# The feed-forward layers' attention: scores formed once in fp32 blocks of 64x64, turned probabilities, four equal steps per tile

## The edit

The scores are formed once, in fp32, as blocks of 64 queries by 128 keys: each of the 16 matmuls of a unit uses 64 rows (one head of a pair) and 64 output partitions (one window) of the array, and neighbours differ in rows, in output partitions or in both; the two heads go to different PSUM banks. Queries are no longer normalised; their norm is the scale, and the maximum times the norm the bias, of the exponential, which becomes eight activations of 128x128 per unit. Keys are normalised by GpSimd. The probabilities are turned on TensorE (eight fp32 transposes of 128x128 per unit) and copied to SBUF by ScalarE. The bf16 scores, the casts for them, the second scores with their masks, the diagonal and its matmuls are gone. The clip of the sums goes from VectorE to GpSimd. A turn of the loop is now four steps, each with a unit at every stage, and the feed-forward in pieces between them.

```diff
             def scores(n, b):
-                pe.wait_ge(rounded, n.cur(b))
-                for i in range(2):
-                    nc.tensor.matmul(pair(b)[:, i, :].rearrange("p (j n) -> p j n", j=2), m.ident_b[:, :],
-                                     m.mask_q[:, bass.ds(n.later, 1), :].broadcast_to([P, 2, 2 * P]),
+                pe.wait_ge(qk_evicted, n.cur(b))
+                for h2 in range(2):
+                    nc.tensor.matmul(pair(b)[:, h2, :].rearrange("p (j n) -> p j n", j=PAIRS), m.ident_b[:, :],
+                                     m.mask[:, bass.ds(n.later, 1), :].broadcast_to([P, PAIRS, P]),
                                      start=True, stop=False, skip_group_check=True)
                 for j in range(PAIRS):
-                    for w in range(2):
-                        o_ = (j % 2 * 2 + w) * P
-                        last = nc.tensor.matmul(
-                            pair(b)[:, j // 2, o_:o_ + P], q_rnd[b % 2][:, j, w, :, :].rearrange("p h i -> p (h i)"),
-                            k_rnd[b % 2][:, j, w:w + 2, :].rearrange("p a j -> p (a j)"),
-                            start=False, stop=True, skip_group_check=True)
+                    for h2 in range(2):
+                        for w in range(2):
+                            half = slice(FD * h2, FD * h2 + FD)
+                            last = nc.tensor.matmul(
+                                pair(b)[WIN * w:WIN * (w + 1), h2, j * P:(j + 1) * P],
+                                qkT[b][half, 0, j, WIN * (w + 1):WIN * (w + 2)],
+                                qkT[b][half, 1, j, WIN * w:WIN * (w + 2)],
+                                start=False, stop=True, skip_group_check=True)
                 last.then_inc(s_ready, 1)
-            def scores_turned(n, b):
-                pe.wait_ge(d_ready, n.cur(b))
-                for w in range(2):
-                    mask = m.mask_k[:, bass.ds(n.later, 1), :] if w == 0 else m.mask_k[:, 1:2, :]
-                    nc.tensor.matmul(pair(b)[:, w, :].rearrange("p (h i) -> p h i", h=FH), m.ident_b[:, :],
-                                     mask.broadcast_to([P, FH, WIN]),
-                                     start=True, stop=False, skip_group_check=True)
-                    nc.tensor.matmul(pair(b)[:, w, :], m.ones_b[:, :], diag[b % 2][:, w, :, :].rearrange("p j i -> p (j i)"),
-                                     start=False, stop=False, skip_group_check=True)
-                    for j in range(PAIRS):
-                        last = nc.tensor.matmul(
-                            pair(b)[:, w, j * P:(j + 1) * P], k_blk[b][:, j, w:w + 2, :].rearrange("p a j -> p (a j)"),
-                            q_pad[b][:, j, w, :, :].rearrange("p h i -> p (h i)"),
-                            start=False, stop=True, skip_group_check=True)
-                last.then_inc(st_ready, 1)
+            def turn_probs(n, b):
+                pe.wait_ge(p_ready, n.cur(b))
+                for h in range(FH):
+                    last = nc.tensor.transpose(pair(b)[:, h // 4, (h % 4) * P:(h % 4 + 1) * P],
+                                               rot[b][:, h * P:(h + 1) * P], m.ident[:, :])
+                last.then_inc(pt_ready, 1)
             def outputs(n, b):
-                pe.wait_ge(p_ready, n.cur(b))
+                pe.wait_ge(pt_evicted, n.cur(b))
                 pe.wait_ge(v_evicted, n.cur(b))
                 pe.wait_ge(vmix_done[b], n.copied() + 16)
                 pe.wait_ge(vprev_done[b], n.copied())
-                probs = rot[b][:, :].rearrange("p (w h i) -> p w h i", w=2, h=FH)
                 for h in range(FH):
                     for w in range(2):
                         last = nc.tensor.matmul(
                             pair(b)[WIN * w:WIN * (w + 1), h // 4, (h % 4) * (FD + 1):(h % 4 + 1) * (FD + 1)],
-                            probs[:, w, h, :], (v_cur if w else v_mix)[b][:, h, :], start=True, stop=True)
+                            probsT[b % 2][:, h, WIN * w:WIN * (w + 1)], (v_cur if w else v_mix)[b][:, h, :],
+                            start=True, stop=True)
                 last.then_inc(pv_ready, 1)
...
             def turn(n, f, x):
                 if n:
+                    project_qk(n, 3)
                     turn_qk(n, 1)
+                    turn_probs(n, 0)
                 if f:
+                    project_out(f, 0)
+                if n:
                     scores(n, 1)
+                    outputs(n, 0)
+                    project_v(n, 3)
+                if f:
+                    project_out(f, 1)
+                if n:
+                    turn_outputs(n, 0)
+                if x:
+                    project_qk(x, 0)
+                if n:
+                    turn_qk(n, 2)
                 if f:
                     centre(f)
                 if n:
+                    turn_probs(n, 1)
+                    scores(n, 2)
                 if f:
                     variance(f, n)
                 if n:
+                    outputs(n, 1)
+                if x:
+                    if f:
+                        pe.wait_ge(lv_ready, f.now())
+                    project_v(x, 0)
+                if n:
+                    turn_outputs(n, 1)
                 if f:
+                    if x:
+                        pe.wait_ge(v_evicted, x.cur(0))
                     gated(f, 0, n is None)
+                if x:
+                    project_qk(x, 1)
+                if n:
+                    turn_qk(n, 3)
+                    turn_probs(n, 2)
+                    scores(n, 3)
                 if f:
                     gated(f, 1, n is None)
                 if n:
+                    outputs(n, 2)
                 if f:
                     gated(f, 2, n is None)
+                if n:
+                    turn_outputs(n, 2)
+                if x:
+                    project_qk(x, 2)
+                    if f:
+                        pe.wait_ge(u_ready, f.chunk(CH - 1))
+                    project_v(x, 1)
+                    turn_qk(x, 0)
                 if f:
                     project_down(f, n is None)
+                if n:
+                    turn_probs(n, 3)
+                if x:
+                    scores(x, 0)
+                if n:
                     outputs(n, 3)
+                if x:
+                    project_v(x, 2)
+                if n:
                     turn_outputs(n, 3)
...
             def evict_qk(n, b):
                 if isinstance(n.it, int):
-                    act.wait_ge(zeroed, 2)
+                    act.wait_ge(zeroed, 1)
                 act.wait_ge(tr_ready, n.cur(b))
-                act.wait_ge(st_ready, n.prev(b))
+                act.wait_ge(s_ready, n.prev(b))
                 act.wait_ge(kprev_done[b], n.copied())
-                nc.scalar.activation(k_blk[b][:, :, 1:3, :], pair(b)[:, 1, :].rearrange("p (j w i) -> p j w i", j=PAIRS, w=2), ACT.Copy)
-                qt = pair(b)[:, 0, :].rearrange("p (j w i) -> p j w i", j=PAIRS, w=2)
-                nc.scalar.activation(q_pad[b][0:64, :, :, 0, :], qt[0:64], ACT.Copy)
-                nc.scalar.activation(q_pad[b][64:128, :, :, 1, :], qt[64:128], ACT.Copy).then_inc(qk_evicted, 1)
+                nc.scalar.activation(qkT[b][:, :, :, WIN:3 * WIN], pair(b).rearrange("p q (j i) -> p q j i", j=PAIRS),
+                                     ACT.Copy).then_inc(qk_evicted, 1)
+            def exponentials(n, b):
+                act.wait_ge(shift_ready, n.cur(b))
+                for h in range(FH):
+                    last = nc.scalar.activation(rot[b][:, h * P:(h + 1) * P], pair(b)[:, h % 2, (h // 2) * P:(h // 2 + 1) * P],
+                                                ACT.Exp, bias=shift[:, b, h:h + 1], scale=rnorm[:, b, h:h + 1])
+                last.then_inc(p_ready, 1)
+            def evict_probs(n, b):
+                act.wait_ge(pt_ready, n.cur(b))
+                act.wait_ge(pv_ready, n.cur(b) - 2)
+                nc.scalar.activation(probsT[b % 2][:, :, :].rearrange("p h t -> p (h t)"),
+                                     pair(b).rearrange("p a n -> p (a n)"), ACT.Copy).then_inc(pt_evicted, 1)
...
             def turn(n, f, x):
                 if not n:
                     nc.scalar.preload_act_table_set("natural_log_exp_and_others")
                 if n:
+                    squares(n, 3)
                     evict_qk(n, 1)
+                    evict_probs(n, 0)
+                    exponentials(n, 1)
+                    values(n, 3)
+                    norms(n, 3)
+                    evict_outputs(n, 0)
+                if x:
+                    squares(x, 0)
+                if n:
+                    evict_qk(n, 2)
                 if f:
                     square_centred(f)
                 if n:
+                    evict_probs(n, 1)
                 if f:
                     deviation(f)
                 if n:
+                    exponentials(n, 2)
+                if x:
+                    values(x, 0)
```

(200 more changed lines are left out.)

111 lines of the change are left out of this document (22 added, 89 removed).

## What the kernel has to compute

```python
        def local_attention(q, k, v):
            b, h, n, d = q.shape
            w = n // WINDOW
            bq = q.reshape(b, h, w, WINDOW, d) * QK_SCALE
            ...
            sim = jnp.einsum('bhwid,bhwjd->bhwij', bq, bk)
            ...
            sim = jnp.where(mask, -jnp.finfo(sim.dtype).max, sim)
            attn = jax.nn.softmax(sim, axis=-1)
            out = jnp.einsum('bhwij,bhwjd->bhwid', attn, bv)

        def _layer(x, wqkv, qs, ksc, wo, lg, lb, w1, b1, w2, b2):
            h = shift_token(x)
            qkv = h @ wqkv
            ...
            q = l2norm(q) * qs
            k = l2norm(k) * ksc
            q, k = rotary_xpos(q, k)
            o = local_attention(q, k, v)
            x = x + o @ wo
            h = shift_token(x)
            h = (h - mu) / jnp.sqrt(var + 1e-05) * lg + lb
            h = h @ w1 + b1
            a, g = jnp.split(h, 2, axis=-1)
            h = a * jax.nn.gelu(g, approximate=False)
            x = x + h @ w2 + b2
```

## The kernel as it stood

| | before |
|---|---|
| time, median of 3 runs (lowest to highest) | 2729.31 us (2728.47 to 2732.96) |
| the profiled execution: time, span | 2734.27 us, 2732.6 us |
| busy TensorE, VectorE, ScalarE, GpSimd, share of the span | 90%, 77%, 53%, 29% |
| busy TensorE, VectorE, ScalarE, GpSimd in 600 to 660 us (first FFN) | 54.04, 46.63, 28.31, 22.51 us of 60 |
| granted TensorE clock in 160 to 830 us | 0.99 of full speed |
| VectorE: normalise (L851), round queries (L857), mean of one | 1380 ns, 691 ns, 128 times each |
| GpSimd: spread the maximum (L986), add (L981), mean of one | 2361 ns, 2352 ns, 128 times each |
| ScalarE: exponential of 128x1024 (L750), smallest activation of 128x16 (L717) | 1017 ns, 218 ns |

### One profiled run, no edit

The page is one execution under the profiler, slowest core; times in us unless marked ns, Lnnn a source line. Parts: engine busy times, 40 slices in busy tenths (PEclk is TensorE's granted clock), DMA queues, the critical chain, the costliest instruction groups (busy, mean ns, idle before and its releaser), DMA issues. The chain is left out here.

```text
span 2732.6 us, 46204 instructions
## 1 busy us (share of the span) xinstructions
PE 2448.5 (90%) x15788; PEld 1242.6 (45%) x15788; DVE 2109.5 (77%) x3000; ACT 1440.6 (53%) x2053; POOL 797.6 (29%) x572
## 2 busy tenths in 40 slices
PE   4799889988999879999999999978889999998887
PEld 2555555555555532222222222235555555555554
DVE  3777777777878559998999899457777777778784
ACT  2455445544454443776767677745445544454543
POOL 3333333333323252121212121033333333324230
PEclk8999999999999987999999999989999999999998
DMA  5111111111111034121212111011111111111111
GB/s 125 39 42 29 37 29 41 29 38 29 36 31 33 11 106 67 29 50 28 51 29 49 29 49 26 1 33 36 37 29 41 29 37 29 41 30 32 32 31 31
DMA packets 155648, 104.61 MB, mean 38 GB/s; under 512 B 104230, under 2 KB 131152, under 8 KB 153232
## 3 DMA queue, kind: packets, MB, share of 16 engines
q1 hardware_dynamic: 120976, 72.52, 11.6%
q0 software_dynamic: 32656, 29.30, 4.9%
q10 hardware_dynamic: 1904, 1.31, 0.2%
HBM read 34.87 MB, written 8.65 MB: 16 GB/s over the span
## 5 line engine op out<-in xcount | busy, mean ns | idle before, releaser
L1474 DVE TENSOR_REDUCE att_neg_half<-psum 128x1 f32<-128x512 f32 x1024 | 654.8, 684 | 29.4 <-PE psum L1375 26.8
L1449 ACT ACTIVATE att_probs<-psum 128x1024 f32<-128x1024 f32 x512 | 496.8, 1023 | 241.4 <-PE psum L1398 239.6
L981 POOL TENSOR_TENSOR f_rot<-f_rot 128x1024 f32<-128x1024 f32 x128 | 301.0, 2352 | 1022.7 <-DVE f_rot L836 1022.7
L986 POOL TENSOR_TENSOR f_diag<-f_neg_max,ident 128x1024 bf16<-128x1024 f32 x128 | 300.8, 2361 | 128.8 <-DVE f_neg_max L865 128.8
L717 ACT ACTIVATE f_log_ss<-f_ssc 128x16 f32<-128x16 f32 x128 | 27.9, 218 | 572.8 <-DVE f_ssc L845 572.8
L573 PEld LDWEIGHTS psum<-f_q_pad,f_k_blk 128*128 128x128 f32 x2048 | 268.9, 191 | 36.9
L1398 PE MATMUL psum<-Q,K 96*128 96x512 bf16 x1024 | 270.7, 386 | 11.4 <-issue 10.7
L525 PE MATMUL psum<-wqkv,f_hT 128*128 128x512 f32 (+1 forms) x512 | 250.7, 613 | 26.6 <-DMA f_hT<-xs 17.8
L1409 PE MATMUL psum<-att_probs,att_vq 128*9 128x512 f32 x2048 | 271.4, 602 | 0.6 <-ACT att_probs L1449 0.6
L573 PE MATMUL psum<-f_q_pad,f_k_blk 128*128 128x128 f32 x2048 | 269.9, 275 | 0.0
L857 DVE CAST f_q_rnd<-f_q_pad 128x1024 bf16<-128x1024 f32 x128 | 88.5, 691 | 192.3 <-ACT f_q_pad L731 192.3
(11 more groups left out here) (159 smaller groups left out, 4061.7 us busy)
## 6 DMA issues: line engine op xcount, KB each, us to landing
f_v_mix<-f_v_cur SPq DMA_DIRECT2D x256, 130.0 KB, 2.2
f_k_blk<-f_k_blk SPq DMA_DIRECT2D x128, 128.0 KB, 2.3
Q<-qk_parts POOLq DMA_DIRECT2D x16, 576.0 KB, 2.3
K<-qk_parts POOLq DMA_DIRECT2D x48, 192.0 KB, 9.1
f_hT<-xs SPq DMA_DIRECT2D x64, 128.0 KB, 2.5
qk_parts<-prj_parts SPq DMA_DIRECT2D x16, 256.0 KB, 4.7
Qm<-qk_parts POOLq DMA_DIRECT2D x40, 64.0 KB, 2.2
Km<-qk_parts POOLq DMA_DIRECT2D x80, 32.0 KB, 2.4
```

What stands on the lines that cost most here:

```text
L981: nc.gpsimd.tensor_tensor(rot[b][:, :], rot[b][:, :], rot2[b % 2][:, :], ALU.add).then_inc(add_done, 1)
L986: nc.gpsimd.tensor_tensor(diag[b % 2][:, :, :, :], neg_max[:, b, :].rearrange("p (j w) -> p w j", w=2).unsqueeze(3).broadcast_to([P, 2, PA ...
L1449: nc.scalar.activation(probs[u % 2][:, 2 * e:2 * e + 2, :], e_slot(e), ACT.Exp, scale=float(DH) ** -0.5).then_inc(e_done, 1)
L1474: last = nc.vector.tensor_reduce(neg_half[:, q.slot(ahead), row, kc:kc + 1], bank[:, :], AX.X, ALU.max, negate=True)
```

## Measured

Slower: a run takes 3.0% more time than it did.

The changed kernel takes 2815.05 us (median; 2813.14 to 2819.58) where the kernel before took 2731.01 us beside it: 1.030 of it, 95% interval 1.0283 to 1.0317, 84 us slower. The forecast was 2570 us.

A forecast was written before the change was run, and what follows sets the result against it. TensorE's matmuls were taken to set the pace: 3.55 us go and 2.35 come per unit, so 4.8 us less per tile and 154 us over 32 tiles. Forecast 2570 us, 2460 to 2680 eight times in ten.

The forecast's parts named there:

- A unit's new matmuls: On TensorE, per unit: masks 0.44 us, eight turns of probabilities 1.0, sixteen fp32 score blocks 0.9; together 2.35 us.
- The saving of 4.8 us per tile: On TensorE: 3.55 us of matmuls go and 2.35 come per unit, 1.2 us less, 4.8 per tile.
- The feared case: Score blocks on TensorE run one after another, 3.5 us instead of 0.9; about 2900 us; chance of slower 0.10.
- I expect the unbusy 5 to 6 us of a tile to stay: TensorE's unbusy time per tile remains 5 to 6 us rather than vanishing, as each unit's chain grows.
- ScalarE at some 9 us in a step of 13 still fits: ScalarE gains eight exponentials, 2.4 us, and a copy, 1 us, yet at 9 of 13 us will not bound.
- longer than estimated: On ScalarE: eight small exponentials per unit take 2.4 us, estimated from the 218 ns of the smallest activation.

## Afterwards

### Why the prediction was wrong

The forecast was 159 us faster; the kernel became 84 us slower. The main cause is the new order of the engines' programs: it closes a round through ScalarE's exponentials, a way that leads from one unit's exponentials through the work queued behind them to the next unit's, so TensorE, which was to set the pace, waits. In the second layer it stands idle 9.75 us of a tile instead of 5.61, and an estimated 7.0 us of the tile run at 1.2 GHz instead of 3.4. With the same instructions in another order on all four engines, and one wait more, the kernel took 2472 us.

- **The matmuls were priced rightly.** A unit's new matmuls were put at 2.35 us and took 2.43 (masks 0.53, blocks 1.03, turns 0.87). The saving of 4.8 us per tile is there too, once nothing waits: in the new order TensorE is busy 44.4 us of a first-layer tile, where the kernel before had 49.35, both at full clock. The feared case, blocks one after another at 3.5 us, did not come: sixteen blocks took 1.03 us. The Trainium skill, "TensorE: Matmul & The Clock Gate", section on packing small matmuls, says that tiles at different positions of the array overlap; the trace agrees, for fp32 in quarters too.
- **The step that failed: "I expect the unbusy 5 to 6 us of a tile to stay".** The prediction saw that each unit's chain grows and that other work waits behind it, but put that at nothing. In the changed kernel TensorE's idle time grew by 4.1 us per tile in the second layer. Its longest waits, 4.28 us for a division on VectorE and 2.18 us for a copy of values on ScalarE, both go back to work that stands behind exponentials in ScalarE's order. Forming the down projection twice, 2.6 us more of matmuls per tile, cost 5 us in all: ahead of such a wait TensorE's work no longer counted, so a saving there could not show either.
- **"ScalarE at some 9 us in a step of 13 still fits" was right as a sum and wrong as a reason.** ScalarE was busy 34.65 us per tile, 8.7 per step. But its exponentials lay in the round: with one exponential in place of eight, which spares 7.5 us per tile and leaves out the queries' norm and the maximum, the kernel took 2628 us, 187 less, of which an estimated 127 are left when the clock's share is taken off. In the new order the same edit was worth 19 us, so there the exponentials do not close the round. Busy share says how full an engine is, not whether its delay is waited for.
- **The exponentials were also longer than estimated**, 2.90 us per unit for 2.4: the estimate started from the 218 ns of an activation of 128x16, and each one of 128x128 with a scale and a bias of its own takes 466 ns. The Trainium skill, "ScalarE: Activation LUTs", section on what a table load costs, gives 186 ns plus 0.833 per element and about 93 ns for each pointer operand; by it two pointers and 128 elements make an estimated 479 ns, which the trace bears out.
- **The clock was left out.** After the wait of 4.28 us the next projection took 3.61 us for 1.88. With matmuls that nobody reads put into the waits, the granted clock of 600 us rose from 0.95 to 0.99, and the kernel took 2755 us, 60 less. The Trainium skill, "TensorE: Matmul & The Clock Gate", section on oscillation, describes a kernel that pauses in each pass of its loop and starts each pass at the lower clock, and advises a loop that keeps TensorE fed; the trace agrees.
- **Where the round was tightest:** ScalarE's squares of the next tile's unit 2, behind eight exponentials and two evictions. VectorE stood idle 6.68 us for them, TensorE 4.28 us for VectorE. That one activation moved ahead of the exponentials gave 2711 us, 104 us less, and TensorE's wait for VectorE's division was gone. Moving the division that TensorE directly waited for gave 2857 us, slower: its delay came from further back, and the move delayed the maximum on which the next exponentials wait.

Not tried: the best order for the kernel before. So how the 259 us between it and the reordered kernel are shared between the new instructions and the order stays open, but not without a bound. Had TensorE never been idle in the kernel before, its 49.35 busy us of a first-layer tile would still be 3.5 us more than the reordered tile's 45.9; over 32 tiles that is an estimated 110 us that no order of the old matmuls at that pace could have given.

### What to carry to other kernels

When a change rewrites the order of several in-order engines, price the round, not the busy shares: follow one released buffer through all engines back to its next release, with everything that stands in front in each queue. A wait is undone where the late work started, not where it is felt; a move that only shifts it shows up as the same microseconds before another instruction. Put activations that release a bank or start another engine ahead of long ones that nobody waits for yet; here one such move was worth 104 us. Before judging new instructions, try them in a second order.

### What the hardware showed

Sixteen fp32 matmuls of 64 rows, 64 output partitions and 128 columns took 1.03 us, about the time of five of the full-height ones at 0.22 us each. Eight activations of 128x128 with a scale and a bias of their own took 2.90 us together where one of 128x1024 takes 1.02. Six added matmuls of 512 columns per tile, put into two waits, made a kernel 60 us faster, with a granted clock of 0.99 for 0.95.
